# Turning softmax probabilities on VectorE in 32x32 blocks, with values laid on the rows of their heads

**Trace summary.** The page is one execution under the profiler, slowest core; times in us unless marked ns, Lnnn a source line. Parts: engine busy times, 40 slices in busy tenths (PEclk is TensorE's granted clock), DMA queues, the critical chain, the costliest instruction groups (busy, mean ns, idle before and its releaser), DMA issues. The chain is left out here.

```text
span 4862.9 us, 128394 instructions
## 1 busy us (share of the span) xinstructions
PE 3872.6 (80%) x50656; PEld 2440.3 (50%) x50848; DVE 3642.0 (75%) x4510; ACT 2553.2 (53%) x3793; POOL 2095.4 (43%) x1291
## 2 busy tenths in 40 slices
PE   3565666567889788888888888898888888898886
PEld 1121222215656566655656565665656556566654
DVE  5777778876877777777777777778777777777774
ACT  2333333334666566565555655556556656556653
POOL 1333233335454444444445444444545454444442
PEclk7767777768999999999999999999999999999998
DMA  1000000005334343343443334434343434443433
GB/s 31 2 2 2 2 2 2 2 2 130 96 92 101 95 111 95 90 97 94 104 104 96 92 93 105 99 92 103 94 109 92 98 93 100 102 104 92 95 92 89
DMA packets 121854, 376.81 MB, mean 77 GB/s; under 512 B 35176, under 2 KB 40944, under 8 KB 111184
## 3 DMA queue, kind: packets, MB, share of 16 engines
q1 hardware_dynamic: 121360, 368.87, 30.9%
HBM read 50.11 MB, written 4.19 MB: 11 GB/s over the span
## 5 line engine op out<-in xcount | busy, mean ns | idle before, releaser
L1123 POOL TENSOR_TENSOR pr<-pr,qinv 128x1024 f32<-128x1024 f32 x192 | 382.1, 1990 | 1457.5 <-DVE pr L1228 1457.5
L788 PE MATMUL ring<-xin,wqk 128*128 128x256 f32 x3072 | 752.8, 393 | 173.5 <-DVE xin L1162 96.6
L788 PEld LDWEIGHTS ring<-xin,wqk 128*128 128x128 f32 x3072 | 588.8, 195 | 408.0 <-issue 250.3
L967 ACT ACTIVATE sqs<-ring 128x512 f32<-128x512 f32 x768 | 446.3, 594 | 403.1 <-PE ring L788 402.6
L393 POOL TENSOR_TENSOR dBu<-dtx,bsp 128x1024 f32<-128x1024 f32 x128 | 324.7, 2540 | 751.5 <-DVE dtx L453 434.6
L1012 ACT COPY prt<-ps_p 64x1024 f32<-64x1024 f32 x384 | 387.0, 1008 | 386.5 <-PE ps_p L848 384.2
L296 PE MATMUL ps_y<-hc,m_ident 128*128 128x512 f32 x512 | 377.3, 878 | 243.4 <-DVE hc L468 243.4
L1190 DVE SCALAR_TENSOR_TENSOR sines<-ring,parq,tabs 128x512 f32<-128x512 f32 x768 | 570.6, 743 | 0.0
L461 DVE TENSOR_TENSOR_SCAN hs<-dA,state,dBu 128x512 f32<-128x512 f32 x256 | 508.6, 2027 | 21.3 <-POOL dBu L393 21.3
L1235 DVE TENSOR_REDUCE ssum<-pr 128x16 f32<-128x1024 f32 x192 | 234.0, 1219 | 372.6 <-ACT pr L995 371.0
L1116 POOL TENSOR_TENSOR qr<-qr,moved 128x1024 f32<-128x1024 f32 x192 | 462.7, 2410 | 3.5 <-DMA moved<-sines 3.5
(11 more groups left out here) (130 smaller groups left out, 6489.9 us busy)
## 6 DMA issues: line engine op xcount, KB each, us to landing
moved<-sines SPq DMA_DIRECT2D x1536, 128.0 KB, 2.4
vals<-vals SPq DMA_DIRECT2D x96, 768.0 KB
tabs<-in_tables SPq DMA_DIRECT2D x49, 512.0 KB, 3.6
vals<-vals SPq DMA_DIRECT2D x96, 128.0 KB
vals<-vhalo SPq DMA_DIRECT2D x96, 128.0 KB
vhalo<-vals SPq DMA_DIRECT2D x95, 128.0 KB, 3.0
wqk<-in_wqk SPq DMA_DIRECT2D x6, 1024.0 KB, 4.8
wv<-in_wv SPq DMA_DIRECT2D x6, 512.0 KB, 5.2
```

What stands on the lines that cost most here:

```text
L788: last = nc.tensor.matmul(ps_of(job)[:, TILE * c:TILE * (c + 1)], wqk[:, kq, 4 * o + 2 * g + c, :], xin[:, b, :], start=True, stop=True)
L967: nc.scalar.activation(sqs[:, kq, 2 * g:2 * g + 2, :], ps_of(job), ACT.Square).then_inc(squared, 1)
L1123: nc.gpsimd.tensor_tensor(v, v, qinv[:, k % 2, :].unsqueeze(2).broadcast_to([P, 2 * NWIN, 2 * WIN]), ALU.mult).then_inc(q_scaled, 1)
```

**Starting point.**

| What | Before |
|---|---|
| time, median of 3 (lowest to highest) | 4873.01 us (4862.37 to 4881.31) |
| profiled execution: time / span | 4864.65 / 4862.9 us |
| busy: PE / DVE / ACT / POOL | 80% / 75% / 53% / 43% |
| 3000 to 3680 us: PE / DVE / ACT / POOL busy, of 680 us | 590.30 / 515.25 / 405.01 / 322.58 us |
| granted TensorE clock there | 0.96 |
| 2000 to 4600 us: sums of the softmax on DVE (one a unit) | 135 |

**Computes.**

```python
sim = jnp.einsum('bhwie,bhwje->bhwij', bq, bk2) * QK_SCALE
sim = jnp.where(mask, -jnp.finfo(sim.dtype).max, sim)
attn = jax.nn.softmax(sim, -1)
out = jnp.einsum('bhwij,bhwje->bhwie', attn, bv2)
```

**Patch.** The transposes leave TensorE and their copies leave ScalarE: VectorE turns the 128x1024 probabilities in 32x32 blocks, SBUF to SBUF. The values are computed so that each group of 32 rows holds the heads whose probabilities land there, and no DMA spreads them. A unit's weighting is now two parts of 36 matmuls with 32 rows each, the first ahead of the q norms and the second behind them; the value matmuls go from 4 a batch to 32. The copies that shift the tokens of the layer's input and of the attention's sum, and the bias of the normalised rows, go from VectorE to ScalarE. GpSimd's join is cut in two instructions.

```diff
-                    for n in range(2):
-                        last = nc.tensor.matmul(ring[:, bank_of(job) + n, :], xin[:, b, P * i:P * (i + 1)], wv[:, 512 * n:512 * (n + 1)],
-                                                start=True, stop=True)
+                    for w in range(4):
+                        at = INNER // 4 * (w % 2)
+                        for c in range(4):
+                            last = nc.tensor.matmul(ring[32 * c:32 * c + 32, bank_of(job) + w // 2, at:at + INNER // 4],
+                                                    xin[:, b, WIN * (4 * i + w):WIN * (4 * i + w + 1)],
+                                                    wv[:, INNER // 4 * c:INNER // 4 * (c + 1)], start=True, stop=True)
...
+                if part == 0:
+                    wait_alone(pe, turned, n + 1, spare["pe"])
...
+                else:
+                    wait_alone(pe, pv_half, n + 1, spare["pe"])
+                for block_of_keys in range(1 + NWIN):
+                    lo, hi = max(2 * WIN * block_of_keys - WIN, 0), min(2 * WIN * block_of_keys + WIN, 2 * WIN * NWIN)
+                    q_lo, q_hi = max(WIN * (block_of_keys - 1), 0), min(WIN * (block_of_keys + 1), TILE)
+                    for half in range(2):
+                        for c in (part, part + 2):
+                            r = slice(32 * c, 32 * c + 32)
+                            at = TILE * (c % 2)
+                            last = nc.tensor.matmul(ps_p[64 * half:64 * half + 64, c // 2, at + q_lo:at + q_hi],
+                                                    vals[r, b, block_of_keys, o, half, :], prt[r, half, lo:hi],
+                                                    start=(part + block_of_keys == 0), stop=(block_of_keys == NWIN),
+                                                    skip_group_check=True)
+                last.then_inc(pv_done if part else pv_half, 1)
...
-                    if has(it, s - 2):
-                        turn(it, s - 2)
...
                         norm_k(it, s)
+                    if has(it, s - 2):
+                        weigh(it, s - 2, 0)
+                    if has(it, s):
                         norm_q(it, s)
                     if has(it, s - 2):
-                        weigh(it, s - 2)
+                        weigh(it, s - 2, 1)
...
+            def shift_in(it, b):
+
+
+                i = it % NT
+                for lower in range(2):
+                    r = slice(64 * lower, 64 * lower + 64)
+                    col = b * ROW + PAD - lower + i * TILE
+                    nc.scalar.copy(xin[r, b, :], xt[r, bass.ds(col, TILE)]).then_inc(xin_ready, 1)
+
+            def shift_x1(t):
+                wait_taken(act, t, ("wo0", None))
+                wait_taken(act, t, ("wo1", None))
+                for lower in range(2):
+                    r = slice(64 * lower, 64 * lower + 64)
+                    nc.scalar.copy(xf[r], x1[r, :, 1 - lower:1 - lower + TILE]).then_inc(xf_shifted, 1)
+
+            def move_normed(t):
+
+                act.wait_ge(xn_scaled, t + 1)
+                nc.scalar.activation(xn[:], xsq[:], ACT.Identity, bias=par[:, LB:LB + 1]).then_inc(xn_ready, 1)
...
-            def take_turned(it, k):
-                n = it * UNITS + k
-                act.wait_ge(turned, n + 1)
-                wait_from(act, pv_done, n)
-                for lower in range(2):
-                    r = slice(64 * lower, 64 * lower + 64)
-                    last = nc.scalar.copy(prt[r, :, :, :, lower].rearrange("p h k c q -> p (h k c) q"),
-                                          ps_p[r].rearrange("p h (m q) -> p (h m) q", q=WIN))
-                last.then_inc(turned_read, 1)
...
+                    if s == 1 and has_turn(it, 0):
+                        shift_in(it, 1)
                     if s == 3 and has_turn(it, 1):
                         square_deviation(it - 1)
-                    if has(it, s - 2):
-                        take_turned(it, s - 2)
+                    if s == 3 and has_turn(it, 0) and not (isinstance(it, int) and it + 1 == TURNS):
+                        shift_in(it + 1, 0)
...
+                    if s == 2 and has_turn(it, 1):
+                        shift_x1(it - 1)
...
+                    if s == 3 and has_turn(it, 1):
+                        move_normed(it - 1)
...
-                if kq:
-                    v = kr[:, k % UNITS, :, HALO:]
-                else:
-                    v = qr[:, k % 2]
-                nc.gpsimd.tensor_tensor(v, v, moved[:, kq], ALU.add).then_inc(added[kq], 1)
+                for c in (0, 2):
+                    v = kr[:, k % UNITS, c:c + 2, HALO:] if kq else qr[:, k % 2, c:c + 2]
+                    last = nc.gpsimd.tensor_tensor(v, v, moved[:, kq, c:c + 2], ALU.add)
+                last.then_inc(added[kq], 1)
...
+            def turn(it, s):
+                n = it * UNITS + s
+                dve.wait_ge(p_normed, n + 1)
+                wait_from(dve, pv_done, n)
+                nc.vector.transpose(prt[:].rearrange("p h k -> p (h k)"),
+                                    pr[:, s % 2].rearrange("p h k -> p (h k)")).then_inc(turned, 1)
...
-                dve.wait_ge(ff_dve, t * 4 + 3)
-                nc.vector.tensor_scalar(xn[:], xsq[:], par[:, LB:LB + 1], None, ALU.add).then_inc(ff_dve, 1)
...
-                    if s == 1 and has_turn(it, 0):
-                        shift_in(it, 1)
                     if s == 0 and has_turn(it, 2):
                         through_gate(it - 2, 0)
+                    if has(it, s - 2):
+                        turn(it, s - 2)
...
-                        shift_x1(it - 1)
...
-                    if s == 3 and has_turn(it, 0) and not (isinstance(it, int) and it + 1 == TURNS):
-                        shift_in(it + 1, 0)
...
-        "wv": wqkv[:, :, 2 * INNER:].transpose(1, 0, 2).reshape(P, -1),
+        "wv": wqkv[:, :, 2 * INNER:].reshape(DEPTH, DIM, 2, 4, 2, DH).transpose(1, 0, 3, 2, 4, 5).reshape(P, -1),
```

More of the change, by code:

```diff
@@ L68, in wait_from @@
         eng.wait_ge(sem, value)
-def pos(w):
-    return (w % 2) * 4 + w // 2
 def phase_norm(nc, x, xt, identity):
@@ L604, in phase_layers @@
         sinv = sb("sinv", [P, 2, 2 * NWIN])
-        prt = sb("prt", [P, 2, 4, 4, 2, WIN])
-        vals = sb("vals", [P, 4, INNER])
-        vhalo = sb("vhalo", [P, INNER])
+        prt = sb("prt", [P, 2, 512])
+        vals = sb("vals", [P, BATCH, 1 + NWIN, 2, 2, DH])
         ot = sb("ot", [P, BATCH, 2, 4, TILE])
@@ L643, in phase_layers @@
         turned = sem("l_turned")
-        turned_read = sem("turned_read")
+        pv_half = sem("pv_half")
         pv_done = sem("pv_done")
@@ L647, in phase_layers @@
         x1_step = sem("x1_step")
-        ff_dve = sem("ff_dve")
+        xf_shifted = sem("xf_shifted")
+        xn_scaled = sem("xn_scaled")
+        xn_ready = sem("xn_ready")
         ff_act = sem("ff_act")
         gated = sem("gated")
-        vals_kept = sem("vals_kept")
-        vals_in = sem("vals_in")
+        vals_kept = [sem(f"vals_kept{b}") for b in range(BATCH)]
         spare = {e: sem(f"spare_{e}") for e in ("sp", "pe", "pool", "dve")}
@@ L697, in swap @@
                     sp.dma_start(moved[r:r + WIN, kq], sines[other:other + WIN, kq]).then_inc(swapped[kq], 16)
[L699 to L705, removed]
             def keep_values(it, b):
-                g = it * BATCH + b
-                sp.wait_ge(vals_in, 48 * g + 48)
-                sp.dma_start(vhalo[WIN * b:WIN * (b + 1), :], vals[P - WIN:, 3, :]).then_inc(vals_kept, 16)
+                wait_alone(sp, pv_done, it * UNITS + 2 * b + 2, spare["sp"])
+                sp.dma_start(vals[:, b, 0], vals[:, b, NWIN]).then_inc(vals_kept[b], 16)
             def next_tables(it, i):
@@ L749, in move_turn @@
                     swap(it, s, 0)
-                    if s == 0 and not (first and isinstance(l, int)):
-                        keep_values(it - 1, 1)
                     if s == 0 and first:
                         load_v(l)
-                    if s == 2:
-                        keep_values(it, 0)
                     if s == 2 and isinstance(i, int) and i == 1:
@@ L760, in move_turn @@
                         next_tables(it, i)
-                    if s in (1, 3):
-                        spread_values(it, s // 2)
+                    if s == 1 and not (first and isinstance(l, int)):
+                        keep_values(it - 1, 1)
+                    if s == 3:
+                        keep_values(it, 0)
                     if s == 3 and first:
@@ L776, in _ @@
             sp.wait_ge(tab_in, 16 * (TURNS + 1))
+            sp.wait_ge(vals_kept[0], 16 * TURNS)
         @block.tensor
@@ L824, in scores @@
                             r = slice(64 * half, 64 * half + 64)
-                            last = nc.tensor.matmul(ps_s[32 * c:32 * c + 32, half, 64 * pos(w):64 * pos(w) + 64],
+                            last = nc.tensor.matmul(ps_s[32 * c:32 * c + 32, half, 64 * w:64 * w + 64],
```

(76 more changed lines are left out.)

**After the run.** The edit cost 4.1% of the run time.

The changed kernel took 5066.01 us (median of 4 runs, 5062.55 to 5069.03) against 4867.69 us for the kernel before (median of 4, with one run more than in the table above): a ratio of 1.0408, with a 95% interval of 1.0374 to 1.0442. The loss is 198 us, or 4.1 us in each of 48 turns.

What follows compares the result with a forecast made beforehand. VectorE was taken to set the pace of most units, TensorE close behind. 4.3 + 0.6 - 4.9 + 5.3 - 1.8 = 3.5 us of 77 us a turn, 170 us over 48 turns, gave 4,700 us, range 4,500 to 4,930.

Steps and rivals of the forecast that it cites:

- Stalls of 1.8 us a turn from the longer instruction stream: On TensorE, the longer instruction stream should add issue stalls, taken as a loss of 1.8 us a turn.
- The 5.3 us a turn that should come back: Where projections, gates or value copies come last: earlier copies and weighting and a less delayed exponential gain 5.3 us a turn.
- the prediction's terms for turn, return and stalls: Per turn: VectorE's turn costs 4.9 us, less TensorE and ScalarE work returns 5.3 us, stalls cost 1.8 us.
- the 1.1 us of transposes "with their stalls": Work TensorE loses per unit when the transposes leave it, put at 1.1 us including their stalls.
- The gain from moving copies to ScalarE: Bias and shifted input off VectorE at a turn's end gain about 4.3 us a turn; the other batch's input 0.6 us.
- TensorE waits 2.39 us for that input: At the end of a turn, TensorE waits 2.39 us for the shifted input before it can open the next turn.
- The turn on VectorE at 1.22 us: VectorE's new turn should cost what the sum over the same 128x1024 elements does: 1.22 us, or 4.9 us a turn.
- The weighting at 2.1 us a unit: TensorE's weighting stays at 2.1 us a unit with 144 records for 64, if 32-row tiles overlap like the scores' tiles.
- The feared case: 32-row weighting tiles overlap no better than old: 4.6 us a unit, TensorE the bound, near 4,950 us; slower overall 0.20.

**Why the prediction was wrong.**

It forecast 4,700 us and a gain; 5066.01 us and a loss came.

The main cause of the loss is a side effect: the change moved TensorE's loop in its instruction stream. TensorE stands idle for 1 to 3 us with nothing to wait for at fixed records of the code, in each turn of the loop. Two such pairs of places lie 255 and 768 instructions apart, so these are taken to be crossings from one fetched block of 256 instructions to the next. In the kernel before, the loop begins about 128 instructions ahead of a block's end, in the changed one about 40, which moves every crossing in the body. With nothing but that first instruction set to the start of a block, the changed kernel took 4908.8 us, 1.0061 of the kernel before on that chip, where without it the ratio is 1.0408: 3.5 of the 4.1 per cent. Conversely, the kernel before with its loop 44 instructions ahead of a block's end took 4955.7 us instead of 4885.7. And with both loops unrolled nine times, where each copy has its waits at other records, the changed kernel took 4898.1 us and the kernel before 4857.9: 1.008. So, the place aside, the change costs 0.6 to 0.8 per cent, where 3.5 per cent of gain were forecast.

Most of what the place costs in the changed kernel is paid through the clock. The mean granted clock from 2000 to 4600 us was 0.96 before, 0.91 after, and 0.95 with the loop aligned. Alignment changes no matmul, yet TensorE's busy time fell from 69.8 to 66.8 us a turn and its idle time only from 12.1 to 11.4. An estimate from the clocks of the whole launch (0.902, 0.867 and 0.895 of the profiled executions) agrees: between the two levels that is 953, 1348 and 1030 us at half speed (what is missing to 1, times two, of the span). Half of it is lost work wherever TensorE is busy, at most 9.9, 14.0 and 10.7 us when spread over 48 turns (the Mamba part, at 0.72 to 0.73, is in all three): 4.1 us a turn more after the change, 3.3 us of it given back by the alignment. The measured differences are 4.1 us and, by the medians, 3.3 us. No run moved the clock alone, and which wait makes it fall is not resolved: the waits for nothing that the profile shows come to 7.8 us a turn in the changed kernel and to 7.7 us with the loop aligned. The place can also cost without the clock: in the kernel before, moved to the bad place, the clock was 0.97, and TensorE's idle time grew from 10.0 to 12.9 us a turn.

Point by point:

- Stalls of 1.8 us a turn from the longer instruction stream: this is the step that failed most. The waits for nothing that the profile shows grew from 3.7 to 7.8 us a turn, by 4.0 us, and the clock fell from 0.96 to 0.91. The term counted added stalls as if the old ones stayed put, and as if a stall cost only its length; it had no place for the loop's start or for the clock.
- The 5.3 us a turn that should come back in the units where projections, gates or value copies end last: not seen as a sum. With the loop aligned, the changed kernel is 204 us slower than the kernel with the copies alone, 4.2 us a turn (3.8 us by the ratios, as the two ran on different chips), where the prediction's terms for turn, return and stalls (4.9, 5.3 and 1.8 us) made 1.4 us. How this divides between turn, weighting and longer stream was not separated; the aligned place is also only one place. One of its inputs was misread: the 1.1 us of transposes "with their stalls" are the 3.8 us of matmuls alone, over the 3.5 units of the stretch; with the 2.6 us of stall, for the three units whose transposes are shown, it is 2.1 us each.
- The gain from moving copies to ScalarE (bias and shifted input off VectorE at the end of a turn, 4.3 us, and the other batch's input, 0.6 us): the direction was right. With the copies moved alone the kernel took 4704.9 us, 3.4 us a turn less. The step that failed in part is "TensorE waits 2.39 us for that input": in that kernel TensorE waits 2.3 us (70.0 us, 31 times) at the same place for nothing that the profile shows. A gain that the prediction did not name came instead: TensorE's wait for the norms that VectorE turns behind the bias fell from 67.8 to 5.7 us in 2600 us.
- The turn on VectorE at 1.22 us: right, it took 1.23 us.
- The weighting at 2.1 us a unit: mis-sized. It is busy for 2.83 us, 20 ns a record, so the 32-row tiles do overlap, but less well than the scores' tiles at 12 ns. The feared case, 32 ns a record and 4.6 us a unit, did not come either: the kernel became slower, to which the prediction gave a chance of 0.20, for another reason than the one it named.

The order of the work was not the cause. With the turn 1.3 us earlier on VectorE the kernel took 5053.9 us, and with the exponential ahead of the value copy 5077.3 us. Nor were the narrow value matmuls: with wide ones, which lay the values on other rows than the result needs and moved the loop as well, the kernel took 4801.5 us, but 5081.4 us with its loop put 44 instructions ahead of a block's end.

**What to carry to other kernels.**

When a looped engine shows waits for nothing that the profile names at the same record of the same matmul in each turn, count the instructions between them. Here they lay multiples of 256 apart, which points to block crossings, and the place of the loop's first instruction is then a variable to be set before any other change is judged. A change that adds or removes instructions ahead of or in such a loop is only measured fairly with that place fixed, or over several places. Moving copies off VectorE was worth 3.1% here by itself, hidden in a change that lost 4.1%; parts of a change are worth timing apart.

**What the runs showed of the hardware.**

The place of one jump target was worth 5.5% in a kernel whose work was the same (4801.5 us and 5081.4 us with wide value matmuls, each against the kernel before on its chip). Unrolling TensorE's loop nine times was worth 168 us in the changed kernel; the 12 us in the kernel before are within the interval. The idle time at the jump back can be nearly absent (3.7 us in 2600 us) in one of the slowest runs, so its length does not tell the damage. The two copies of 64x256 took 4.21 us on VectorE at the end of a turn, where GpSimd was at work beside them, 0.60 us in the turn's second step, where it was not, and 0.82 us on ScalarE.
